# A sum of Relus in another division among the engines

### What does this kernel compute?

```python
for e in range(E):
    g = _gate(x, gk1[e], gk2[e])
    y = _conv(g, w1[e], stride=1, pad=1) + b1[e][None, :, None, None]
    y = jax.nn.relu(_bn(y, gamma1[e], beta1[e]))
    y = _conv(y, w2[e], stride=1, pad=1) + b2[e][None, :, None, None]
    y = _bn(y, gamma2[e], beta2[e])
    y = jax.nn.relu(y + x)
    out = out + y
```

### Which lines change?

The sum in the last interior rows (59 to 62) is now computed by VectorE from hinges, max(U, -z_e), one for each expert, with the sum of the -z_e subtracted once. The other interior rows, 7 to 58, go through TensorE in seven groups instead of eight. VectorE applies the Relu of two blocks of the first group only; ScalarE applies all others, and no longer those of the edge rows. GpSimd computes these for three experts as hinges of 512 elements, VectorE for one. TensorE copies the first group while it would wait for the statistics, ahead of the averages, and the second group between them and the first sum. Z is copied from PSUM in two parts for each expert, so that the last row stands ahead of the first seven, and UB gets the last row of U ahead of its first.

In the setting of banks and rows:

```diff
-RELU_ROWS = ((8, 16), (16, 24), (24, 32), (32, 40), (40, 48), (48, 56), (56, H - 1), (6, 8))
+RELU_ROWS = tuple((7 + CR * i, 7 + CR * (i + 1)) for i in range(6)) + ((55, 59),)
 N_RELU = len(RELU_ROWS)
-Z_ORDER = (2, 3, 0, 1)
-COPY_BANKS = (4, 5, 6, 7, 0, 1) * 6
+HINGE_ROWS = (59, H - 1)
+COPY_BANKS = (4, 5, 6, 0, 7, 1) * 5
```

GpSimd:

```diff
-            step(gp.tensor_tensor(Q2[:, 5, :], RSQ[:, 1:1 + NE], PAR[:, G2:G2 + NE], ALU.mult))
+            gp.tensor_tensor(Q2[:, 5, :], RSQ[:, 1:1 + NE], PAR[:, G2:G2 + NE], ALU.mult).then_inc(scale_ready, 1)
+            gp.wait_ge(scale_ready, 1)
             gp.wait_ge(mean_ready, 1)
-            step(gp.tensor_tensor(Q2[:, 6, :], N4[:, 2, :], Q2[:, 5, :], ALU.mult))
-            gp.tensor_tensor(Q2[:, 6, :], Q2[:, 6, :], PAR[:, BE2:BE2 + NE], ALU.add).then_inc(bn2_ready, 1)
-            gp.wait_ge(norm2_done, 1)
-            edge = lambda m: m[:, 6 * W:(H - 1) * W].rearrange("p (r c) -> p r c", c=W)[:, :, 0:W:W - 1]
-
-            sides = Z[:, :, 6 * W:7 * W:W - 1]
-            step(gp.tensor_tensor(ZC[:, :, :], sides, Q2[:, 5, :].rearrange("p (e a) -> p e a", a=1).broadcast_to([P, NE, 2]), ALU.mult))
-            step(gp.tensor_tensor(ZC[:, :, :], ZC[:, :, :], Q2[:, 6, :].rearrange("p (e a) -> p e a", a=1).broadcast_to([P, NE, 2]), ALU.add))
-            gp.tensor_tensor(EC[:, :, :, :], edge(U).rearrange("p (a r) c -> p a r c", a=1).broadcast_to([P, NE, H - 7, 2]),
-                             ZC[:, :, :].rearrange("p e (a c) -> p e a c", a=1).broadcast_to([P, NE, H - 7, 2]), ALU.add).then_inc(edge_cols_step, 1)
+            by_column = lambda m: m.rearrange("p (e a) -> p e a", a=1).broadcast_to([P, NE, 4])
+            offsets = NZ[:, :, 4]
+            step(gp.tensor_tensor(offsets, N4[:, 2, :], Q2[:, 5, :], ALU.mult))
+            gp.tensor_tensor(offsets, offsets, PAR[:, BE2:BE2 + NE], ALU.subtract).then_inc(offsets_ready, 1)
+            gp.wait_ge(offsets_ready, 1)
+            gp.wait_ge(raw_z_copied, 2 * NE)
+            step(gp.tensor_tensor(NZ[:, :, 0:4], Z[:, :, 7 * W:8 * W:21], by_column(Q2[:, 5, :]), ALU.mult))
+            step(gp.tensor_tensor(NZ[:, :, 0:4], by_column(offsets), NZ[:, :, 0:4], ALU.subtract))
+            edge = lambda m: m[:, 7 * W:(H - 1) * W].rearrange("p (r c) -> p r c", c=W)[:, :, 0:W:W - 1]
+            gp.wait_ge(norm2_done, 2)
+            gp.tensor_tensor(EC[:, :, :, :], edge(U).rearrange("p (a r) c -> p a r c", a=1).broadcast_to([P, NE, H - 8, 2]),
+                             NZ[:, :, 0:4:3].rearrange("p e (a c) -> p e a c", a=1).broadcast_to([P, NE, H - 8, 2]), ALU.subtract).then_inc(edge_cols_step, 1)
+            step(gp.tensor_tensor(NZS[:, :, :], NZ[:, 0:2, :], NZ[:, 2:4, :], ALU.add))
+            gp.tensor_tensor(NZS[:, 0, :], NZS[:, 0, :], NZS[:, 1, :], ALU.add).then_inc(offsets_ready, 1)
...
-            gp.wait_ge(edge_rows_relu, 2)
-            gp.tensor_tensor(T2[2][:, 0:7 * W], T2[2][:, 0:7 * W], T2[3][:, 0:7 * W], ALU.add).then_inc(edge_sum_step, 1)
-            gp.wait_ge(edge_rows_relu, 4)
-            gp.tensor_tensor(T2[0][:, 0:7 * W], T2[0][:, 0:7 * W], T2[1][:, 0:7 * W], ALU.add).then_inc(edge_sum_step, 1)
-            gp.wait_ge(edge_sum_step, 2)
-            gp.tensor_tensor(T2[0][:, 0:7 * W], T2[0][:, 0:7 * W], T2[2][:, 0:7 * W], ALU.add).then_inc(edge_sum_step, 1)
-            gp.wait_ge(edge_sum_step, 3)
-            gp.tensor_tensor(X[:, 0:6 * W], X[:, 0:6 * W], T2[0][:, 0:6 * W], ALU.add).then_inc(edge_rows_added, 1)
-            gp.tensor_tensor(X[:, (H - 1) * W:PIX], X[:, (H - 1) * W:PIX], T2[0][:, 6 * W:7 * W], ALU.add).then_inc(edge_rows_added, 1)
+
+            half = OT[0]
+            gp.wait_ge(edge_rows_shifted, 1)
+            gp.tensor_scalar(half[:, :], T2[1][:, :], NZ[:, 1, 4:5], NZS[:, 0, 4:5], ALU.max, ALU.subtract).then_inc(edge_sum_step, 1)
+            for e in (2, 3):
+                gp.wait_ge(edge_rows_shifted, e)
+                gp.tensor_scalar(T2[e][:, :], T2[e][:, :], NZ[:, e, 4:5], None, ALU.max).then_inc(edge_sum_step, 1)
+                gp.wait_ge(edge_sum_step, 2 * e - 2)
+                gp.tensor_tensor(half[:, :], half[:, :], T2[e][:, :], ALU.add).then_inc(edge_sum_step, 1)
+                gp.wait_ge(edge_sum_step, 2 * e - 1)
+            gp.wait_ge(edge_rows_half, 2)
+            gp.tensor_tensor(X[:, 0:7 * W], X[:, 0:7 * W], half[:, W:CH], ALU.add).then_inc(edge_rows_added, 1)
+            gp.tensor_tensor(X[:, (H - 1) * W:PIX], X[:, (H - 1) * W:PIX], half[:, 0:W], ALU.add).then_inc(edge_rows_added, 1)
```

ScalarE:

```diff
+            act.activation(UB[:, 0:W], X[:, PIX - W:PIX], ACT.Identity, bias=NMR[:, 0:1], scale=RS[:, 0:1]).then_inc(norm2_done, 1)
...
-                act.activation(Z[:, e, :], ps[e][:, :], ACT.Copy).then_inc(raw_z_copied, 1)
+                act.activation(Z[:, e, W:CH], ps[e][:, 0:7 * W], ACT.Copy).then_inc(raw_z_copied, 1)
+                act.activation(Z[:, e, 0:W], ps[e][:, 7 * W:CH], ACT.Copy).then_inc(raw_z_copied, 1)
             act.wait_ge(z_by_expert, 1)
             for i in range(N_RELU):
                 _, m = relu_px(i)
                 if i >= 2:
                     act.wait_ge(experts_summed, i - 1)
-                for b in range(1, B):
+                for b in ((1, 2) if i == 0 else range(B)):
                     act.wait_ge(experts_copied, B * i + b + 1)
                     act.activation(RE[i % 2][:, b, 0:m], copy_bank(i, b)[:, 0:m], ACT.Relu, bias=ZE[:, 0:1]).then_inc(relu_by_scalar, 1)
-                if 1 <= i < 1 + NE:
-                    e = Z_ORDER[i - 1]
-                    act.wait_ge(edge_rows_step, i)
-                    act.activation(T2[e][:, 0:7 * W], T2[e][:, 0:7 * W], ACT.Relu, bias=Q2[:, 6, e:e + 1]).then_inc(edge_rows_relu, 1)
```

TensorE:

```diff
-            fill(6)
+            def relu_done(use):
+
+                if use in (0, 3):
+                    pe.wait_ge(relu_by_vector, 1 + use // 3)
+                else:
+                    pe.wait_ge(relu_by_scalar, use if use < 3 else use - 1)
+
+            def copy_experts(i, b0=0, b1=B):
+
+                a, m = relu_px(i)
+                for b in range(b0, b1):
+                    n = B * i + b
+                    if n >= 6:
+                        relu_done(n - 6)
+                    p = slice(32 * b, 32 * b + 32)
+                    pe.matmul(copy_bank(i, b)[:, 0:m], REPL[p, :, :], U[p, a:a + m], start=True, stop=True).then_inc(experts_copied, 1)
+
+            pe.wait_ge(norm2_done, 2)
+            copy_experts(0, 0, 3)
+            fill(2)
+            pe.wait_ge(raw_z_copied, 2)
+            copy_experts(0, 3, 4)
+            fill(1)
+            pe.wait_ge(raw_z_copied, 4)
             pe.wait_ge(bn_input_ready, 2)
             for e in range(NE):
-                pe.matmul(ps[4][32 * e:32 * e + 32, 0:2], AVG[:, 0, :], D2[:, :, e], start=True, stop=False)
+                pe.matmul(ps[7][32 * e:32 * e + 32, 0:2], AVG[:, 0, :], D2[:, :, e], start=True, stop=False)
             for e in range(NE):
-                ins = pe.matmul(ps[4][32 * e:32 * e + 32, 1:2], AVG[:, 0, :], M2[:, e, 1:2], start=False, stop=True)
+                ins = pe.matmul(ps[7][32 * e:32 * e + 32, 1:2], AVG[:, 0, :], M2[:, e, 1:2], start=False, stop=True)
             ins.then_inc(averaged, 1)
-            pe.matmul(ps[5][:, 0:2 * NE], AVG[:, :, :], D2[:, :, :].rearrange("p i e -> p (i e)"), start=True, stop=False)
-            pe.matmul(ps[5][:, NE:2 * NE], AVG[:, :, :], M2[:, :, 1], start=False, stop=True).then_inc(averaged, 1)
-            fill(1, 6)
-            pe.wait_ge(norm2_done, 1)
-            pe.wait_ge(raw_z_copied, NE)
-            fill(1, 6)
+            pe.matmul(ps[1][:, 0:2 * NE], AVG[:, :, :], D2[:, :, :].rearrange("p i e -> p (i e)"), start=True, stop=False)
+            pe.matmul(ps[1][:, NE:2 * NE], AVG[:, :, :], M2[:, :, 1], start=False, stop=True).then_inc(averaged, 1)
+            pe.wait_ge(raw_z_copied, 2 * NE)
+            fill(1, 2)
+            pe.wait_ge(averages_copied, 1)
+            copy_experts(1, 0, 1)
+            fill(1, 2)
             pe.wait_ge(averages_copied, 2)
-
-            def copy_experts(i):
-
-                a, m = relu_px(i)
-                for b in range(B):
-                    uses = [n for n in range(4 * i + b) if COPY_BANKS[n] == COPY_BANKS[4 * i + b]]
-                    use = uses[-1] if uses else -1
-                    if use >= 0 and use % B == 0:
-                        pe.wait_ge(relu_by_vector, use // B + 1)
-                    elif use >= 0:
-                        pe.wait_ge(relu_by_scalar, use // B * (B - 1) + use % B)
-                    p = slice(32 * b, 32 * b + 32)
-                    pe.matmul(copy_bank(i, b)[:, 0:m], REPL[p, :, :], U[p, a:a + m], start=True, stop=True).then_inc(experts_copied, 1)
-
-            copy_experts(0)
+            copy_experts(1, 1, 2)
+            fill(2, 2)
+            copy_experts(1, 2, 4)
+            fill(1, 2)
 
             for i in range(N_RELU):
-                if i + 1 < N_RELU:
```

(117 more changed lines are left out.)

### Where does the old version spend its time?

One profiled execution on the slowest core, in us unless ns is written; L12 is line 12 of the kernel. 1 busy time (PEld: TensorE's weight loads), 2 busy tenths in 40 slices (PEclk: granted clock), 3 DMA queues, 4 the chain that ended last, 5 costly groups with the idle time before them and its releaser, 6 DMA issues.

```text
span 360.2 us, 13105 instructions
## 1 busy us (share of the span) xinstructions
PE 343.7 (95%) x5868; PEld 278.8 (77%) x5868; DVE 244.6 (68%) x374; ACT 96.0 (27%) x213; POOL 131.6 (37%) x280
## 2 busy tenths in 40 slices
PE   4999999999999999999999999899999999799994
PEld 3567899999999999999999999533376632455672
DVE  4684878888879789888888798734334379802262
ACT  1462002504225025034231050100051269332200
POOL 3538766849888250060141000318020075000001
PEclk9999999999999999999999999999999999999998
DMA  7913000000201203003013733342000000031023
GB/s 239 227 41 97 6 3 2 5 2 24 68 4 31 61 2 77 16 15 77 2 41 92 160 67 83 74 103 61 2 2 2 2 4 0 0 87 42 4 90 149
DMA packets 11688, 18.55 MB, mean 51 GB/s; under 512 B 3760, under 2 KB 4272, under 8 KB 11504
## 3 DMA queue, kind: packets, MB, share of 16 engines
q1 hardware_dynamic: 11056, 16.66, 18.5%
q10 hardware_dynamic: 576, 1.05, 0.8%
HBM read 6.13 MB, written 2.10 MB: 23 GB/s over the span
## 4 chain that ended last, share of the span: by engine, by line
PE 87%; DVE 6%; DMA 2%; issue 1%; POOL 1%; ACT 1%; POOLq 0%; SPq 0%; DVEq 0%; ACTq 0%
PE ps L899 55%; PE ps L1008 8%; PE ps L1108 6%; PE ps L1133 5%; PE ps L1049 3%; PE ps L1079 2%; DMA X<-in_x 2%; PE ps L953 2%; PE ps L1092 1%; PE ps L1039 1%; PE ps L971 1%; DVE UB L1162 1%; DVE ST L1393 1%; PE ps L965 1%; POOL RS L529 0%
## 5 line engine op out<-in xcount | busy, mean ns | idle before, releaser
L899 PE MATMUL ps<-WHI,HI 32*128 32x512 f32 x1152 | 147.5, 385 | 0.5 <-DVE PQ L1166 0.5
L899 PE MATMUL ps<-WHI,LO 32*128 32x512 f32 x1152 | 147.5, 385 | 0.0
L899 PE MATMUL ps<-WLO,HI 32*128 32x512 f32 x1152 | 146.7, 384 | 0.0
L899 PEld LDWEIGHTS ps<-WHI,HI 32*128 32x128 f32 x1152 | 131.3, 183 | 1.2 <-DVE PQ L1166 0.6
L899 PEld LDWEIGHTS ps<-WHI,LO 32*128 32x128 f32 x1152 | 130.8, 183 | 1.5 <-issue 1.0
L899 PEld LDWEIGHTS ps<-WLO,HI 32*128 32x128 f32 x1152 | 131.0, 183 | 0.8
L1196 DVE TENSOR_TENSOR PROD<-ps,PT 128x512 f32<-128x512 f32 x128 | 85.1, 683 | 27.6 <-PE ps L899 27.6
L1204 DVE TENSOR_REDUCE RED<-PROD 128x64 f32<-128x1024 f32 x64 | 78.1, 1220 | 2.2
L548 POOL TENSOR_TENSOR LO<-UB,HI 128x630 fp32r<-128x630 f32 (+1 forms) x24 | 34.8, 1476 | 62.8 <-ACT HI L757 54.7
L793 ACT ACTIVATE SUMS<-TURN 32x128 f32<-32x128 f32 x112 | 34.5, 308 | 52.9 <-DVE TURN L1212 51.7
L757 ACT ACTIVATE HI<-UB 128x630 fp32r<-128x630 f32 (+1 forms) x24 | 15.8, 723 | 92.4 <-PE ps L899 83.9
(11 more groups left out here) (261 smaller groups left out, 314.9 us busy)
## 6 DMA issues: line engine op xcount, KB each, us to landing
SK<-X SPq DMA_DIRECT2D x104, 64.0 KB, 2.0
RA<-in_w SPq DMA_DIRECT2D x12, 192.0 KB, 5.5
out_x<-OT SPq DMA_DIRECT2D x8, 256.0 KB, 2.1
SK<-X SPq DMA_DIRECT2D x4, 384.0 KB, 6.2
YQ<-IMG SPq DMA_DIRECT2D x16, 66.0 KB, 2.4
X<-in_x ACTq DMA_DIRECT2D x4, 256.0 KB, 5.7
X<-in_x SPq DMA_DIRECT2D x4, 256.0 KB, 5.4
W2A<-in_w2a SPq DMA_DIRECT2D x4, 144.0 KB, 2.5
```

The source lines that it names most:

```text
L899: ins = pe.matmul(product_bank(n), strip_pixels(m, b, g, tap), wt[32 * b:32 * b + 32, tap, :], start=(i == 0), stop=(i == PROD_TAPS - 1))
```

### What were the times without the change?

| | |
|---|---|
| median of 3 runs | 361.35 us (361.18 to 361.45) |
| profiled execution, its own time | 362.36 us |
| its span | 360.2 us |
| granted TensorE clock, mean | 0.997 |
| busy TensorE / VectorE / GpSimd / ScalarE | 343.7 / 244.6 / 131.6 / 96.0 us |
| last matmul of the second masked conv ends | 284.5 us |
| first Relu / first sum / first conv3 matmul | 290.61 / 292.92 / 313.69 us |

### What did the forecast say?

GpSimd's longest chain, with VectorE close by, was to bound the stage, then fills before conv3; conv3 at 312.0 instead of 313.69 gains 1.6 us, the rest unchanged: 359.7 us, range 358.7 to 361.1.

### Faster or slower?

Run time went up by 0.61%.

The changed kernel takes 364.25 us (median of 13 runs, 362.42 to 372.06), the kernel before beside it 361.48 us (13 runs, 361.18 to 362.69). The ratio is 1.0061, 95% interval 1.0032 to 1.009: slower, by about 2.2 us.

What follows compares the result with a forecast made beforehand.

Steps and rivals of the forecast that it cites:

- The start: Between masked conv and first sum: Relus start near 289.6 instead of 290.61, the first sum near 291.9 instead of 292.92 us.
- GpSimd's end: GpSimd's longest chain before the last additions: edge columns end near 297.2, five 512-element operations follow, rows added 306.4 to 307.
- The rival: GpSimd's max takes twice 1.4 us, colliding with VectorE's fused operations: rows added at 311, kernel about 363.5; slower overall: 0.09.
- The rounds: Relus and sums: ScalarE 2.43 us a round, TensorE some 2.1; they end near 304.7 and 305.3, no longer the limit.
- The end: After the rows: statistics, last addition, nine fills (4.05 us); conv3 starts near 312.0 instead of 313.69, fills setting it by 0.3.
- three terms: Masked conv's end to first sum, then to last addition of rows, then to conv3: predicted 7.4, 16.0 and 4.05 us.

### Why was the prediction wrong?

The prediction was 359.7 us, faster with a chance of 0.76 and slower with one of 0.09; measured was 364.25 us, against 361.48 before, slower by 0.61%.

The main cause is that the change breaks up the copies of U on TensorE. Each copy reads one quarter of the 128 partitions, and four that stand next to each other run at once: four took 1.07 to 1.14 us, and one by itself 1.05. The Trainium skill states the ground for it: in TensorEngine Tiling (Array Packing), Tiling Modes, different tiles can load weights and run matmuls in parallel. By that rule the traces agree: a group of four at 1.07 us, one at 1.05.

The change puts fills and waits between them, so it pays that time five times ahead of the first sum instead of twice, with eight fills in both kernels. At full clock the first sum then starts 10.6 us after the masked conv, not 8.4 as before or 7.4 as predicted. With the same copies and the same eight fills in another order, each group of four together, it started after 7.3 us: 3.3 us earlier, which is the price of three groups. Done to the kernel before (one fill between each two of its first four copies), the separation cost 3.3 us at full clock, 364.6 against 361.25 us, of which the three fills are 1.9 us at most. It is not the only cause: with the copies together the kernel still took 364.25 us, because a second limit and a fall of the clock stood behind them (at the end of this section).

The steps, one by one:

- The start: the first copies are already there, so the first sum starts near 291.9. This step failed. The prediction has no term for copies that stand apart, as if moving them ahead were free. The averages themselves were late by this: they stood in TensorE's queue behind two copies' worth of time and three fills, at 288.46 instead of 287.64 us, and ZE came at 290.3 instead of 289.55. With the copies together and the same eight fills the first sum started at 291.66, which is what was predicted; the order was the whole of this term.
- The clock: the prediction priced everything at full clock and had no term for a fall. This is a second miss. In the profiled run the granted clock was 0.50 (1.2 GHz) from 292.5 to 298.8 us, after 7.85 us of fills and copies without idle time, and the first sum came at 297.75, 2.5 us later than the 10.60 us of full clock would put it. Eight of the thirteen runs had a mean clock below 0.995; four of these were at 0.986 or less, lower than any of 29 runs of the kernel before beside the experiments. By their clock the other four cannot be told from runs of the kernel before at 0.991 to 0.994. Two traces with broken-up copies, one with the five fills behind the averages and one without them, show the fall ahead of the first sum, and none with the copies together does; but two traces with broken-up copies have no fall there either. Why it comes in one run and not in another is open. The Trainium skill, in TensorE: Matmul & The Clock Gate, Part 1, has the clock set by how busy the engine has recently been; in this trace it fell while the engine was shown as busy throughout (7.85 of 7.85 us), so being busy by the records did not hold it.
- GpSimd's end: its edge columns end near 297.2, and it has added the edge rows near 306.4, with some loss 307. Right in mechanism, too small in size. In the changed kernel the late first sum hides it: the rows were added at 308.98, 4 us before VectorE came to them. With the copies together they were added at 308.73 and VectorE waited 2.2 us for that. The mis-sized terms, in that kernel: the edge columns ended at 299.1, as the subtraction on them took 1.96 us instead of 1.20, their max 1.71 instead of 1.38, and two small sums of the offsets, for which the prediction has no term, 0.9 us; the max with a subtraction in one operation took 2.24 instead of 1.55. The subtraction took 1.93 to 1.97 us in all six traces that have it, also where VectorE stood still for most of it, so VectorE did not cause that; why it is longer than the addition before is open. The plain maxima took 1.56, as reckoned, when VectorE read PSUM or took statistics beside them.
- The rival, the strongest way to slower: GpSimd's maxima take twice their 1.4 us and collide with VectorE's fused operations, the rows are added at 311 and the kernel takes 363.5 us. That this is near the measured 364.25 us is a coincidence: in the changed kernel the rows were added at 308.98, and nothing waited for them. The collisions happened: a fused operation of 512 elements took 1.50 us instead of 0.74, and a max of GpSimd 2.01 instead of 1.56. The Trainium skill says in SBUF — State Buffer, Terms, that the two engines arbitrate for one port pair, of which the loser is fully blocked; the longer durations on both sides agree with a shared port, and no run here separates full blocking from sharing. With the copies apart they cost next to nothing: without VectorE's five operations on rows 59 to 62 the full-clock runs took 362.40 to 362.51 us against 362.42 to 362.63.
- The rounds: ScalarE ends near 304.7 and TensorE near 305.3, which is no longer the limit. Half right. With the copies together they ended at 305.0 and 305.7 and GpSimd was the limit; with the copies apart and VectorE's operations on rows 59 to 62 left out, which changed the full-clock time by 0.2 us at most, the chain of waits ends on ScalarE's Relus and TensorE's sums. From the first sum to the last addition the kernel before took 15.9 us, and the rounds with the change, where nothing on GpSimd or VectorE held them up, 15.6 to 15.9. So with all Relus on ScalarE (2.43 us a round) the rounds came out no shorter; VectorE, freed of Relus, then waits.
- The end: nine fills, not the normalization, set the start of conv3, 4.05 us after the last addition. Right wherever the clock held: 4.20, against 4.87 before.

With both causes out of the way (copies together, the edge rows of two experts left out of GpSimd's chain, three fills more in the wait) the kernel took 359.31 us and its three terms were 7.3, 15.9 and 4.2 us where the prediction had 7.4, 16.0 and 4.05. With the copies together alone, GpSimd's chain (2.3 us) and a clock fall in the 4.2 us wait that it opened (2.1 us) took all of it back: 364.25 us. Kept busy in that wait by seven more fills, the same kernel took 361.78 to 362.05 us in its runs at full clock, still 0.6 us slower than the kernel before at its full clock. So GpSimd's chain is enough by itself to lose the gain. The broken-up copies are too, as far as the traces go: in the three traces of changed kernels with them, one at full clock in this stage, the chain of waits never passes over GpSimd's edge rows. A kernel with the copies apart and a short GpSimd chain was not run. The broken-up copies cost most (3.3 us of the start), and GpSimd's chain stood right behind them.

### What carries over to other kernels?

Price a matmul that uses a part of TensorE's rows by what stands beside it: here a copy that stood by itself took 1.05 us, as long as a whole group of four. Before moving work to wait for less, write down the order of the one engine's queue; the averages here were late because of what was put ahead of them. And when a chain is shortened, look at the next one and at the idle time it opens on TensorE: here a wait of 4.2 us cost another 2.1 in clock.

### What did the runs show of the hardware?

- The granted clock fell to 0.50 in a stretch in which TensorE's records show no idle time at all (7.85 of 7.85 us: fills, copies of 32 rows, small averages), and stayed there for 6.3 us. With copies of the same kind set apart in the kernel before, the profiled run kept 1.00.
- GpSimd's max followed by a subtraction, both with a scalar for each partition, took 2.07 to 2.24 us for 512 elements in all six traces that have it, the plain max 1.56 where VectorE did not disturb it.
- Both kernels have runs about 1 to 2 us longer at a mean clock of 0.991 to 0.994. In three traces, all of kernels with the change, the fall begins between 231.5 and 234 us, in or just behind a stretch (230 to 232 us) in which TensorE was busy for 0.97 or 0.98 of 2 us; in work that the change does not touch. The other five traces, that of the kernel before among them, have the same stretch and no fall there, so what decides it is open.
